# Audio tower on one core: token-major softmax, biases seeded into PSUM, work spread over six tile lags

### What is the reference?

```python
w = softmax(blocks @ w_proj_w + w_proj_b)            # over the 16 rows of a block
wmean = sum(w * blocks)
wvar = sum(w * (blocks - wmean) ** 2)
stats = concat([wmean, sqrt(wvar + VAR_EPS), blocks.max(axis=2)])
h = layernorm(stats @ s_proj_w + s_proj_b) * ln_g + ln_b + pos_emb
a = layernorm(h)
q, k, v = a @ Wq + bq, a @ Wk + bk, a @ Wv + bv      # 8 heads of 64
attn = softmax(sum_d(q * k) * scale)                 # over the heads of one token
state = decay * state + (1 - decay) * attn * v       # along the tokens of a clip
out = (q * state + sigmoid(q * aug_param)) @ Wo + bo
h = h + layernorm(out) * ln_scale + ln_bias
shared = (silu(z @ sw1.T) * (z @ sw3.T)) @ sw2.T     # z = layernorm(h)
out = h + shared + routed experts                     # routed part lands in 8 rows
```

### What was edited?

- **x is loaded twice.** `xx` stays for the weighted sums and the squares. A second copy `xt` has one token on a partition, its 16 rows side by side, so the logits of a block lie on one partition.
- **Softmax in that layout.** The maximum is one reduction, the sum comes with the exponential, and the division moves behind the weighted sums (`inv_sum`). ScalarE copies the weights into the other layout in sixteen pieces. The steps through TensorE go, and so does `hold_clock`.
- **Dots.** VectorE makes twelve of sixteen, with `w_proj` read from PSUM; GpSimd and ScalarE make four.
- **Maxima** are halved four times on VectorE and turned by two transposes instead of eight and a reduction.
- **Biases** of two projections are copied into PSUM by ScalarE and accumulated upon, instead of a one-row matmul.
- **Six tiles of lag.** A period works on tiles k to k - 6; the steps of each engine have a new order. The state product with the decay moves from VectorE to GpSimd, and the head softmax divides as it weighs the values.

```diff
+LAGS = 6
...
+        def window(k):
+            return lambda lag: tile_of(0, k - lag) if 0 <= k - lag < TILES else None
+        def periods(eng, period, between=None):
+            for k in range(LAGS):
+                period(window(k), k)
+                if between:
+                    between(k)
+            with eng.Fori(LAGS // 2, TILES // 2) as h:
                 for c in range(2):
-                    period(tile_of(h, c), tile_of(h, c - 1), tile_of(h, c - 2))
-            period(*tiles(TILES))
-            period(*tiles(TILES + 1))
+                    period(lambda lag: tile_of(h, c - lag), None)
...
+            def load_token_rows(tile):
                 t, p, n = tile
-                buffer_read(tile)
+                done(sp, "maxed8", tile, 2)
+                done(sp, "prod3", tile, 2)
+                for tl in range(2):
+                    sp.dma_start(xt[p][tl * CLIPS:(tl + 1) * CLIPS, :],
+                                 x[:, bass.ds((2 * t + tl) * BLOCK, BLOCK), :].rearrange("b r d -> b (r d)")).then_inc(xt_in[p], 16)
...
+            def window_of_loads(at, k):
+                if at(6):
+                    store(at(6), 1 if is_tile(at(6), TILES - 1) else 2)
+                if at(0):
+                    load_last_token_rows(at(0)) if is_tile(at(0), TILES - 1) else load_token_rows(at(0))
+                if at(1):
+                    load_pos(at(1))
+                if at(0):
+                    load_last_block_rows(at(0)) if is_tile(at(0), TILES - 1) else load_block_rows(at(0))
...
+            def decay_state(tile):
+                done(pool, "stated0", tile)
+                pool.tensor_tensor(decayed[:], state[tile[1]][:, :, 0:CLIPS], decay[:], ALU.mult).then_inc(S["decayedd"], 1)
+            def period(at, k):
+                if at(5):
+                    decay_state(at(5))
+                    residual_bias(at(5))
+                if at(1):
+                    products(at(1))
+                if at(4):
+                    carry_state(at(4))
+                if at(5):
+                    add_aug(at(5))
+                if at(2):
+                    spread_weights(at(2))
+                if at(3):
+                    add_pos(at(3))
+                if at(5):
+                    rstd_of(2, at(5))
+                if at(3):
+                    rstd_of(0, at(3))
+                if at(5):
+                    rstd_of(3, at(5))
+                if at(3):
+                    rstd_of(1, at(3))
...
             def exp_logits(tile):
-                done(act, "shifted", tile)
-                act.activation(expo[:], shifted[:], ACT.Exp).then_inc(S["exped"], 1)
+                done(act, "lmaxed", tile)
+                act.activation(expo[tile[1]][:], logit[:], ACT.Exp, bias=neg_lmax[:, 0:1], accum_out=expo_sum[:, 0:1]).then_inc(S["exped"], 1)
+            def place_weights(tile):
+                done(act, "exped", tile)
+                done(act, "spreaded", tile, 1)
+                for s in range(ST):
+                    for q in range(Q):
+                        last = act.activation(weight[q * BL:(q + 1) * BL, s * JR:(s + 1) * JR],
+                                              expo[tile[1]][s * BL:(s + 1) * BL, q * JR:(q + 1) * JR], ACT.Copy)
+                last.then_inc(S["spaced"], 1)
...
+                done(act, "rdenned", tile)
+                act.activation(mean_var[:, 0, :], sums[:, 0:D], ACT.Identity, scale=inv_sum[:, 0:1])
+                act.activation(mean_sq[:], sums[:, 0:D], ACT.Square, scale=inv_sum[:, 0:1]).then_inc(S["msqed"], 1)
...
+            def seed_token(tile):
+                if is_tile(tile, 0):
+                    act.wait_ge(marked, 1)
+                    act.wait_ge(stats_in, 32)
+                done(act, "h0ced", tile, 1)
+                act.activation(token_p[:, 0:D], sproj_b, ACT.Copy).then_inc(S["seeded0"], 1)
...
+            def period(at, k):
+                if at(4):
+                    attention_in(at(4))
+                if at(5):
+                    augment_tanh(at(5))
+                if at(6):
+                    gate_and_tanh(at(6))
+                if k == TILES + 5:
+                    exp_gates(1, EARLY, TILES)
+                if at(4):
+                    evacuate_a(at(4))
+                if at(5):
+                    seed_out(at(5))
+                if k == TILES + 4:
+                    exp_gates(0, 0, EARLY)
+                if at(6):
+                    evacuate_g(at(6))
+                if at(4):
+                    evacuate_q(at(4))
+                if at(1):
+                    sum_products(at(1))
+                    squares(at(1))
+                    exp_logits(at(1))
+                if at(4):
+                    exp_scores(at(4))
+                if at(5):
+                    ffn_in(at(5))
+                if at(2):
+                    mean_and_square(at(2))
+                if at(1):
+                    place_weights(at(1))
+                if at(2):
+                    seed_token(at(2))
+                    evacuate_maxima(at(2))
+                if at(5):
+                    evacuate_z(at(5))
+                if at(2):
+                    evacuate_stats(at(2))
...
-            def hold_clock(n):
-
-                for _ in range(n):
-                    pe.matmul(bank[0][:, 0:D], ident, const[:, 0:D], start=True, stop=True)
...
+                    last = pe.matmul(token_p[:, 0:D], stats[p][:, c, :], sproj[:, c, :], start=False, stop=(c == 5), skip_group_check=True)
...
+            def period(at, k):
+                if at(3):
+                    project_stats(at(3))
+                if k == 3:
+                    setup()
+                if at(4):
+                    transpose_a(at(4))
+                if at(6):
+                    ffn_up3(at(6))
+                if at(4):
+                    query(at(4))
+                if at(6):
+                    transpose_g(at(6))
+                if at(5):
+                    project_out(at(5))
+                if at(6):
+                    ffn_down(at(6))
+                if k == TILES + 4:
+                    table(3)
+                if at(4):
+                    key(at(4))
+                if at(2):
+                    weighted_sums(at(2))
+                if at(4):
+                    value(at(4))
+                if at(2):
+                    transpose_maxima(at(2))
+                if at(5):
+                    transpose_z(at(5))
+                if at(2):
+                    transpose_stats(at(2))
+                if at(4):
+                    transpose_u(at(4))
+                    transpose_q(at(4))
+                if at(5):
+                    ffn_up1(at(5))
...
+                    last = dve.tensor_tensor_reduce(out=product[:, j, :], in0=xt[p][:, c * D:(c + 1) * D], in1=wproj_p[:, 0:D],
                                                     scale=1.0, scalar=wproj_b[:, 0:1], op0=ALU.mult, op1=ALU.add,
                                                     accum_out=logit[:, c:c + 1])
...
+            def maxima8(tile):
                 p = tile[1]
-                dve.wait_ge(x_in[p], 64 * (tile[2] + 1))
-                rows = xx[p][:, 0, :].rearrange("p (s n) -> p s n", s=ST)
-                dve.tensor_tensor(max2[:], rows[:, :, 0:2 * D], rows[:, :, 2 * D:4 * D], ALU.max).then_inc(S["maxed2"], 1)
+                half = BLOCK // 2 * D
+                done(dve, "maxed1", tile, 1)
+                dve.tensor_tensor(max8[:], xt[p][:, 0:half], xt[p][:, half:], ALU.max).then_inc(S["maxed8"], 1)
             def maxima1(tile):
+                done(dve, "maxed8", tile)
+                dve.tensor_tensor(max8[:, 0:4 * D], max8[:, 0:4 * D], max8[:, 4 * D:8 * D], ALU.max).then_inc(S["maxed4"], 1)
+                done(dve, "maxed4", tile)
+                dve.tensor_tensor(max8[:, 0:2 * D], max8[:, 0:2 * D], max8[:, 2 * D:4 * D], ALU.max).then_inc(S["maxed2"], 1)
                 done(dve, "maxed2", tile)
                 done(dve, "maxT", tile, 1)
...
+                dve.tensor_tensor(max1[:], max8[:, 0:D], max8[:, D:2 * D], ALU.max).then_inc(S["maxed1"], 1)
...
+            def logit_max(tile):
+                done(dve, "dot2", tile)
+                done(dve, "dot3", tile)
+                dve.tensor_reduce(neg_lmax[:], logit[:], AX.X, ALU.max, negate=True).then_inc(S["lmaxed"], 1)
+            def invert_sum(tile):
                 done(dve, "exped", tile)
...
+                dve.reciprocal(inv_sum[:], expo_sum[:]).then_inc(S["rdenned"], 1)
...
+            def weigh_value(tile):
                 done(dve, "sinved", tile)
-                dve.tensor_scalar(attn[:], e_score[:], s_inv[:, 0:1], None, ALU.mult).then_inc(S["attned"], 1)
-
-            def weigh_value(tile):
-                done(dve, "attned", tile)
                 done(dve, "ved", tile)
-                done(dve, "uTed", tile, 1)
```

(215 more changed lines are left out.)

419 lines of the change are left out of this document (120 added, 299 removed).

### What did one profiled run look like?

One profiled execution on the slowest core, in us unless ns is written; L12 is line 12 of the kernel. 1 busy time (PEld: TensorE's weight loads), 2 busy tenths in 40 slices (PEclk: granted clock), 3 DMA queues, 4 the chain that ended last, 5 costly groups with the idle time before them and its releaser, 6 DMA issues. The chain is left out here.

```text
span 778.7 us, 11223 instructions
## 1 busy us (share of the span) xinstructions
PE 644.8 (83%) x3080; PEld 368.5 (47%) x3080; DVE 596.5 (77%) x1368; ACT 401.5 (52%) x1000; POOL 380.1 (49%) x546
## 2 busy tenths in 40 slices
PE   0658988898888898898888888988889889889498
PEld 0334454455445445445445544544544544554253
DVE  3476779779778878877977977887887897778552
ACT  2525556465465555645646646555564564642222
POOL 2474635645654653663563564465466356322131
PEclk9988999999999999999999999999999999999789
DMA  8702063023113203303302311320330330100000
GB/s 330 284 36 88 28 229 122 21 102 122 59 63 121 99 22 121 111 10 121 118 21 104 121 64 57 121 102 20 121 111 10 121 92 29 61 7 1 17 0 0
DMA packets 22959, 65.98 MB, mean 85 GB/s; under 512 B 3472, under 2 KB 9952, under 8 KB 22432
## 3 DMA queue, kind: packets, MB, share of 16 engines
q1 hardware_dynamic: 22944, 65.80, 24.6%
HBM read 62.57 MB, written 3.09 MB: 84 GB/s over the span
## 5 line engine op out<-in xcount | busy, mean ns | idle before, releaser
L719 PE MATMUL psum<-mats,aT 128*128 128x512 f32 x288 | 132.4, 610 | 2.7 <-ACT aT L541 0.7
L382 POOL TENSOR_TENSOR products<-xx,wproj 128x1024 f32<-128x1024 f32 x48 | 113.8, 2372 | 11.9 <-DMA xx<-in_x 11.9
L925 DVE CUSTOM_DVE_ANT_0 product<-xx,wproj,wproj_b 128x256 f32<-128x256 f32 x192 | 103.3, 592 | 11.8 <-DMA xx<-in_x 10.9
L934 DVE TENSOR_TENSOR max<-xx 128x2048 f32<-128x2048 f32 x24 | 92.5, 3856 | 0.0
L678 PE MATMUL psum<-xx,spread 128*32 128x512 f32 x768 | 88.6, 602 | 3.8 <-POOL spread L397 3.6
L702 PE MATMUL psum<-mats,stats 128*128 128x256 f32 x288 | 68.5, 387 | 27.4 <-ACT stats L526 26.8
L497 ACT ACTIVATE xx<-xx 128x4096 f32<-128x4096 f32 x24 | 86.6, 3608 | 0.0
L412 POOL TENSOR_TENSOR oT<-qs,aug 128x512 f32<-128x512 f32 x24 | 30.4, 1265 | 114.1 <-DVE qs L1049 114.1
L719 PEld LDWEIGHTS psum<-mats,aT 128*128 128x128 f32 x288 | 53.7, 193 | 63.9 <-issue 58.9
L506 ACT ACTIVATE products<-products 128x256 f32<-128x256 f32 x192 | 76.7, 401 | 12.4 <-POOL products L385 12.4
L368 POOL TENSOR_TENSOR ve<-mv,const 128x1 f32<-128x1 f32 x96 | 18.4, 191 | 125.0 <-DVE mv L990 125.0
(11 more groups left out here) (170 smaller groups left out, 1286.2 us busy)
## 6 DMA issues: line engine op xcount, KB each, us to landing
xx<-in_x SPq DMA_DIRECT2D x92, 512.0 KB, 5.7
mats<-in_mats SPq DMA_DIRECT2D x1, 3596.0 KB, 19.5
pos<-in_L_tok_pos_emb SPq DMA_DIRECT2D x48, 64.0 KB, 2.7
tower_out<-h SPq DMA_DIRECT2D x47, 64.0 KB, 2.0
experts<-in_experts SPq DMA_DIRECT2D x1, 2048.0 KB, 8.4
rows<-in_rows SPq DMA_DIRECT2D x1, 1796.0 KB, 11.7
xx<-in_zeros SPq DMA_DIRECT2D x2, 512.0 KB, 4.3
xx<-in_experts SPq DMA_DIRECT2D x1, 1024.0 KB, 4.8
```

Of the source, the lines that this page charges most:

```text
L382: pool.tensor_tensor(product[:], xx[p][:, 0, part * JR * D:(part + 1) * JR * D].rearrange("p (j d) -> p j d", j=JR), wproj[:].rearrange("p ...
L719: last = pe.matmul(to, aT[:, c, :], w[:, c, :], start=(c == 0), stop=(c == 1))
L925: last = dve.tensor_tensor_reduce(out=product[:, c % JR, :], in0=xx[p][:, 0, c * D:(c + 1) * D], in1=wproj[:], scale=1.0, scalar=wproj_b[: ...
L934: dve.tensor_tensor(max2[:], rows[:, :, 0:2 * D], rows[:, :, 2 * D:4 * D], ALU.max).then_inc(S["maxed2"], 1)
```

### How long did it take before?

| | |
|---|---|
| median of 3 runs | 779.26 us (778.46 to 779.36) |
| the profiled execution | 780.75 us, span 778.7 us |
| busy: TensorE, VectorE, ScalarE, GpSimd | 644.8 (83%), 596.5 (77%), 401.5 (52%), 380.1 (49%) us |
| moved by DMA | 65.98 MB, 85 GB/s on average |
| granted TensorE clock, mean | 0.978 |

### What was expected?

The period should approach the busiest engine's work, VectorE's 21.1 us, taken as 23 with waiting: 18 full periods 414 us, start about 95, end about 100, tail 34, giving 643; predicted 645 us, 8 in 10 between 602 and 695.

### Did it help?

New time over old: 1.205, so slower.

The changed kernel takes 939.91 us (median of 4 runs, 933.61 to 942.25) against 779.09 us before: 1.205 times the time before, 95% interval 1.199 to 1.212. It is slower by 161 us.

What follows compares the result with a forecast made beforehand.

Steps and rivals of the forecast that it cites:

- the overlap of the loads: DMA loads of x, now read twice: about 4.2 MB per period, 182 GB/s, should still fit beside the work.
- The strongest way to the other side: TensorE clock without fillers falls to half, 19 us become 38, kernel ends near 910 us; slower given 0.06.
- The sums of work: Engine work per steady period: VectorE 21.1 us, TensorE about 19, ScalarE about 18; with some waiting, 23 us a period.
- Start and end: Six partly filled periods at the start with first loads about 95 us, six at the end about 100, routed tail 34.

### Why was the prediction wrong?

The forecast was 645 us, faster with a chance of 0.93; the kernel took 940 us, against 779 before.

**The main cause is the order in which the new `xx` load walks through x: quarters of a block outermost, a count of 4, where it had been 32 clips.** It runs at about 105 GB/s on some two tenths of the DMA engines, instead of up to 410 to 430 GB/s; four packets are under way at a time instead of sixteen. With that order alone put back, all else of the change kept, the kernel took 716.0 us, 224 us less. With the new layout kept but each load split in four, so that 32 clips are outermost, it took 721.6 us, 0.928 times the kernel before. The Trainium skill, DMA: Bandwidth & Descriptors, section "Why a DMA increments its semaphore by 16 and not by 1", states that a copy is spread over the largest number of engines, up to 16, that divides the outermost counts of both its sides. By that rule 4 and 128 give four engines, and the traces agree: 105 of 410 GB/s is a quarter.

**The order was so costly because those four engines then had no time left.** The same order put into the kernel before costs 25.5 us, all at the start. There `xx` takes the four engines some 20 us (2.1 MB at 104 GB/s) of a period of 28, and the load is issued 22 us before GpSimd, its first reader, whose wait of 1.9 us a tile did not lengthen the period, and 35 us before VectorE reads it. After the change the `xt` load takes up all sixteen engines, these four among them, for another 10 us a tile (2.1 MB at 220 GB/s). With about 1 us for the small loads and stores that is an estimate of 31 us a tile, and a steady tile took 32.2. From 200 to 700 us fewer than four packets were under way in only 2% of the time; that they are always on the same four engines is inferred. One `xx` buffer shows the same from its side: 37 us from issue to data, 11 of them behind other transfers, and 26 us until the weighted sums free it again make 63.3 us for two tiles, and ScalarE's squares, in the middle of an in-order queue, pass the wait on to every engine. No run gave the load a third buffer or an earlier issue, so what these would have saved is not shown. Nor does the refill wait for the sums alone: from 200 to 700 us the issuing queue stood 192 us at the store of a result, which is ahead of the load, and 1 us for the sums, because the two come at nearly the same moment.

**The step that failed** was the overlap of the loads: that 4.2 MB a period, 182 GB/s, "should still fit", because 85 GB/s had taken a DMA share of 0.25. So the load's wait stood in the sum at nothing; it measured 10.8 us a tile on ScalarE. That treated the engines as one pool that any transfer can fill, and the rate as a property of the bytes. Even with the order mended 188 GB/s took a share of 0.70, not the 0.55 that this ratio gives, because `xt` moves slowly too. The full diff had the changed order in plain sight, and I read it as a change of layout only. The second reading matters beside it: with the slow order kept and the `xt` loads cut to a sixteenth the kernel took 796.9 us.

**The strongest way to the other side came near the right time, 910 us, by luck.** It said that without the filler matmuls the granted clock falls to half and TensorE's 19 us a tile become 38. The clock did fall, to 0.80 on average. It was a result of the waiting: with the load's order mended and still no filler, the clock was 1.00 in the steady period and the kernel took 716 us. After the change TensorE was busy 43.5 us in 63 us for two tiles, 21.7 a tile and not 38, against 19.35 with the order mended. So an estimate of what the lower clock cost is 2.4 us of TensorE time a tile, while TensorE waited 8.1 us a tile behind ScalarE alone.

**The sums of work were near.** With the load mended, a steady period held 19.4 us on TensorE (19 forecast), 18.5 on ScalarE (18) and 18.3 on VectorE (21.1); 23.8 us a period against 23. VectorE was lower since its 2048-wide maximum fell from 3.9 to 2.3 us, which I had not counted, and its twelve dots took 5.05 us a tile instead of 5.9. What is left of waiting is in the main the `xt` load, which queues behind the store of a result that comes in mid-period: VectorE waits 4.2 us a tile for it, and 37% of the chain of waits from 330 to 362 us is that load. No run moved it.

**Start and end were mis-sized, and this would have put even the mended kernel outside my range of 602 to 695.** In the kernel with the order put back, the first full period begins at 135.5 us (95 forecast), 18 full periods take 429.0 (414), and the rest 149.5 (134). Partly filled periods are not shorter: the squares of the first tiles lie 21.5 to 28.8 us apart there. Each still has its chain of dependent steps, and the DMA share was 0.79 from 21 to 136 us, with the weights beside two readings of x; no run separates the two.

### What carries over to other kernels?

When a diff reorders a DMA's access pattern, look at its outermost count before its bytes: four transfers of the same 512 KB took 37 us from first issue to data instead of about 14, and the flat DMA line at two tenths, in a page where a load heads the chain, is the sign. Price a load on the engines that it really uses, together with everything else that they carry in a period: the same slow order cost 25 us where those engines needed 20 us of a 28 us period, and 224 us where they needed some 31 us and everything else 23.6. In this kernel four more lags added four periods that cost nearly as much as full ones.

### What did the runs show of the hardware?

- **A load to 64 partitions ran at little more than half the rate.** With the order of `xx` mended, the windows during the `xt` load (64 partitions, 16 KB each) and during the `xx` load (128 partitions, 4 KB each) both show a full DMA share, at 220 and at 400 GB/s:

```profile
340.00:349.00 9.00, 6.71 (x40) 3.41 (x32) 7.05 (x12) 7.92 (x29) 5.11 (x8) 1.00 1.03 220
351.00:355.50 4.50, 4.03 (x17) 2.42 (x15) 3.79 (x18) 1.96 (x8) 3.25 (x3) 1.00 1.03 400
```

  The size of the rows explains little of it. The first tile's `xt` comes in rows of 4 KB, also to 64 partitions a transfer, and moved at 251 GB/s:

```profile
7.00:13.00 6.00, 0.32 (x1) 0.00 (x0) 3.87 (x19) 0.00 (x0) 0.00 (x0) 1.00 1.03 251
```

  The Trainium skill, SBUF — State Buffer, section "Door 1: The DMA port swizzle", states that the rate depends on how many of the 16 ports a transfer's partitions reach, and by its map 64 neighbouring partitions reach half of them; the trace agrees with that. With each `xx` load split into transfers to 32 partitions they moved at 288 GB/s (334 to 338 us of that run), more than `xt`; why is open.
- **VectorE and GpSimd held each other up.** In the kernel before, the 2048-wide maximum took 4.05 us while GpSimd multiplied, and 2.28 us at 67.45 us, where no product of GpSimd ran beside it (with the quarters outermost, which moved GpSimd's products in time, 2.28 us was its median); GpSimd's small addition beside it took 2.13 us instead of 0.20, and VectorE's 8-wide scaling 2.29 us, against 0.23 at its shortest (timeline, 428 to 436 us):

```profile
428.10 2.35 POOL L382 TENSOR_TENSOR products<-xx,wproj 128x1024 f32<-128x1024 f32 x1
428.56 4.05 DVE L934 TENSOR_TENSOR max<-xx 128x2048 f32<-128x2048 f32 x1
430.53 2.13 POOL L385 TENSOR_TENSOR products<-products,wproj_b 128x4 f32<-128x4 f32 x1
432.62 2.36 POOL L382 TENSOR_TENSOR products<-xx,wproj 128x1024 f32<-128x1024 f32 x1
432.71 2.29 DVE L1025 TENSOR_SCALAR attn<-e_score,s_inv 128x8 f32<-128x8 f32 x1
...
435.06 0.20 POOL L385 TENSOR_TENSOR products<-products,wproj_b 128x4 f32<-128x4 f32 x1
```

  In the changed kernel the same maximum starts first (495.97 us) and takes 2.28 us; now GpSimd's one-wide multiplication (496.53 us) takes 1.77 us, against 0.19 before, and ends with it.
- **Issuing the slow load took longer too.** In the steady part, issuing four `xx` loads took 2.5 to 2.8 us with the clips outermost, about 5 us with the quarters outermost in the kernel before, and 4.7 to 21.5 us in the changed kernel, where an `xt` load and the load before are still in the queue. What holds the issuer is not shown.
